# A transformer block on one core: the feed-forward output product moves behind the scores of the next step

### What does this kernel compute?

```python
q = x @ Wq + bq
kv = (x @ Wdown + bdown) @ Wup + bup          # 512 -> 128 -> 1024, then k, v
...
att = jnp.einsum('bthd,btgd->bthg', q, k) / jnp.sqrt(jnp.float32(Dh))
att = jax.nn.softmax(att, axis=-1)
out = jnp.einsum('bthg,btgd->bthd', att, v)
...
return out @ Wout + bout
...
# feed-forward: 512 -> 64, 16 hidden units for each of the 64, summed back to 64 -> 512
s = jnp.einsum('btd,dm->btm', x, Win) + bin_
h = jax.nn.relu(s[..., None] * W1 + b1)
g = jnp.einsum('btmh,mh->btm', h, W2) + b2
out = jnp.einsum('btm,md->btd', g, Wout) + bout
...
x = x + attention(layernorm(x))
x = x + feed_forward(layernorm(x))
```

### What was edited?

In step s TensorE goes from the heads product directly to the scores of the next step, and the feed-forward output product of block s-4 comes behind those scores, ahead of the latent product. The waits of the scores now stand ahead of the last matmul of the heads product. VectorE does the output addition of block s-4 at the start of step s, ahead of the centring of the scores, and SyncE stores that block at the start of step s. The tail, which ends the pipeline for the last three blocks, gets the addition, the product and the store of one block more.

```diff
--- before.py
+++ after.py
@@ -329,6 +329,10 @@
         def _(sp):
             def step(s, par):
 
+                if live(s - 4):
+                    wait_block(sp, out_summed, TILES, s - 4)
+                    sp.dma_start(out_blocks[s - 4], out_tok[par][:, :, :]).then_inc(stored[par], 16)
+
                 if live(s - 2):
                     wait_block(sp, o_moved, 16, s - 2)
                     wait_block(sp, oT_split, TILES, s - 3)
@@ -358,9 +362,6 @@
                     wait_block(sp, o_in, 16 * QUAD, s - 2)
                     sp.dma_start(o_dram, o_quad[:, :, :, :, :].rearrange("p q c t d -> p (q c t d)")).then_inc(o_moved, 16)
 
-                if live(s - 3):
-                    wait_block(sp, out_summed, TILES, s - 3)
-                    sp.dma_start(out_blocks[s - 3], out_tok[1 - par][:, :, :]).then_inc(stored[1 - par], 16)
 
             sp.dma_start(x_tok[0][:, :, :], x_blocks[0]).then_inc(x_in[0], 16)
             def weight_in(i, raw, src):
@@ -401,6 +402,8 @@
 
             def tail(d, e, f):
 
+                wait_block(sp, out_summed, TILES, d - 1)
+                sp.dma_start(out_blocks[d - 1], out_tok[0][:, :, :]).then_inc(stored[0], 16)
                 wait_block(sp, o_moved, 16, e)
                 wait_block(sp, oT_split, TILES, d)
                 for head in range(QUAD):
@@ -980,6 +983,8 @@
                     return
                 if at(s, 3):
                     dve.wait_ge(tables_in, 16 * TABLE_DMAS)
+                if live(s - 4):
+                    add_out(s - 4, par)
                 if live(s - 1):
                     center_scores(s - 1)
                 if live(s - 3):
@@ -1013,9 +1018,6 @@
                     ln2_aggregate(s - 2)
                 if live(s + 1):
                     split_lo(s + 1, xT_hi, xT[HI], xT[LO], xT_split, BANK_XT)
-                if live(s - 3):
-                    add_out(s - 3, 1 - par)
-
             def x2T_lo_half(b, i, bank):
 
                 wait_half(x2T_hi, b, i)
@@ -1055,6 +1057,7 @@
             def tail(d, e, f):
 
                 center_scores(f)
+                add_out(d - 1, 0)
                 x2T_lo_half(d, 0, BANK_OT)
                 sum_exps(f)
                 invert_sums(f)
@@ -1254,7 +1257,7 @@
                                                 start=(n + c == 0), stop=(n == 2 and c == KC - 1))
                 last.then_inc(y_done, 1)
 
-            def head_outputs(b):
+            def head_outputs(b, waits_of_next=None):
 
                 wait_block(pe, vrows_turned, TILES, b)
                 wait_bank(pe, (v_turned, TILES, b + 1), (o_evacuated, TILES, b - 1))
@@ -1262,21 +1265,21 @@
                 for t in range(TILES):
                     for pair in range(PAIRS):
                         for quad in range(QUAD):
+                            if waits_of_next and (t, pair, quad) == (TILES - 1, PAIRS - 1, QUAD - 1):
+                                waits_of_next()
                             rows = slice(DH * quad, DH * quad + DH)
                             last = nc.tensor.matmul(
                                 ps[rows, BANK_O + t, :].rearrange("p (c r o h) -> p c r o h", c=C, o=2, h=H)[:, :, pair],
                                 v_rows[:, t, quad, pair, :], p_diag[:, :, :, t, quad, pair, :], start=True, stop=True)
                     last.then_inc(o_done, 1)
 
-            def ffn_output(b, waits_of_next, *bank_users, g_sb=g_parts, bank=BANK_OT):
+            def ffn_output(b, *bank_users, g_sb=g_parts, bank=BANK_OT):
 
                 weights(b, W_2)
                 wait_block(pe, g_split, TILES, b)
                 wait_bank(pe, *bank_users)
                 for t in range(TILES):
                     for w in (HI, LO):
-                        if waits_of_next and (t, w) == (TILES - 1, LO):
-                            waits_of_next()
                         last = nc.tensor.matmul(ps[:, bank + t, :], g_sb[:, t, :], w2o[w][:, :],
                                                 start=(w == HI), stop=(w == LO))
                     last.then_inc(f2_done, 1)
@@ -1309,6 +1312,8 @@
                     return
                 if live(s - 1):
                     scores(s - 1)
+                if live(s - 4):
+                    ffn_output(s - 4)
                 if live(s):
                     latent(s)
                 if live(s - 3):
@@ -1329,15 +1334,12 @@
                 if live(s + 1):
                     xT_transposes(s + 1)
                 if live(s - 1):
-                    head_outputs(s - 1)
-                if live(s - 3):
-                    ffn_output(s - 3, (lambda: scores_waits(s)) if live(s) else None)
-                elif live(s):
-                    scores_waits(s)
+                    head_outputs(s - 1, (lambda: scores_waits(s)) if live(s) else None)
 
             def tail(d, e, f):
 
                 scores(f)
+                ffn_output(d - 1)
                 x2T_transposes(d, out_tok[1], BANK_OT, (out_summed, TILES, d - 1))
                 ffn_input(d, (k_turned, TILES, f), (s_ready, 1, d - 1))
                 out_product(e, 0, (s_centered, TILES, f))
@@ -1357,13 +1359,13 @@
                 x2T_transposes(e, out_tok[0], BANK_O)
                 hidden_sums(d, (x2T_split, 2, d))
                 ffn_input(e, (s_ready, 1, d))
-                ffn_output(d, None)
+                ffn_output(d)
                 x2T_transposes(f, last_xn2, BANK_S, (x1_ready, TILES, f))
                 ffn_input(f, (s_ready, 1, e))
                 hidden_sums(e, (out_summed, TILES, d))
                 hidden_sums(f, (x2T_split, 2, e), h_sb=last_h, bank=BANK_O)
-                ffn_output(e, None)
-                ffn_output(f, None, g_sb=last_g, bank=BANK_O)
+                ffn_output(e)
+                ffn_output(f, g_sb=last_g, bank=BANK_O)
 
             pe.wait_ge(consts_set, 7)
             xT_transposes(0)
```

### What does the profiler show before the change?

The page is one execution under the profiler, slowest core; times in us unless marked ns, Lnnn a source line. Parts: engine busy times, 40 slices in busy tenths (PEclk is TensorE's granted clock), DMA queues, the critical chain, the costliest instruction groups (busy, mean ns, idle before and its releaser), DMA issues.

```text
span 847.0 us, 26414 instructions
## 1 busy us (share of the span) xinstructions
PE 809.3 (96%) x10504; PEld 682.8 (81%) x10504; DVE 684.2 (81%) x1026; ACT 545.2 (64%) x1142; POOL 617.7 (73%) x587
## 2 busy tenths in 40 slices
PE   3889999999999999999999999999999999999795
PEld 3667888888888888888888888888888888888674
DVE  5788888888788888788888878888878888887856
ACT  5556666677666667667666766666776666675343
POOL 4688787777778777778777777877777887776831
PEclk9999999999999999999999999999999999999999
DMA  8444443444443454453345444335444334534401
GB/s 239 136 139 135 129 132 114 149 157 139 152 130 118 111 161 140 151 154 110 113 138 160 135 152 134 113 110 161 143 148 155 114 116 129 161 112 130 136 14 75
DMA packets 58597, 113.16 MB, mean 134 GB/s; under 512 B 15936, under 2 KB 32320, under 8 KB 58560
## 3 DMA queue, kind: packets, MB, share of 16 engines
q1 hardware_dynamic: 58064, 111.86, 43.4%
q10 hardware_dynamic: 496, 0.79, 0.4%
HBM read 54.41 MB, written 33.03 MB: 103 GB/s over the span
## 4 chain that ended last, share of the span: by engine, by line
PE 89%; DVE 5%; POOL 2%; ACT 1%; DMA 1%; issue 1%; SPq 0%; ACTq 0%; DVEq 0%; POOLq 0%
PE ps L1253 20%; PE ps L1190 20%; PE ps L1233 10%; PE ps L1219 7%; PE ps L1266 7%; PE ps L1135 7%; PE ps L1201 5%; PE ps L1173 5%; PE ps L1159 5%; PE ps L1280 4%; DMA x_tok<-in_L_attn_x_dram 1%; DVE k_col L835 0%; DVE v_col L835 0%; DVE h_ffn L1043 0%; POOL v_col L466 0%
## 5 line engine op out<-in xcount | busy, mean ns | idle before, releaser
L674 ACT ACTIVATE h_ffn<-s_ffn,b_col,w_col 128x256 f32<-128x256 f32 x244 | 126.7, 590 | 4.8 <-issue 2.1
L511 POOL TENSOR_TENSOR prob<-prob,p_rsum 128x512 f32<-128x512 f32 x64 | 66.6, 1061 | 84.8 <-DVE p_rsum L892 84.8
L717 ACT ACTIVATE g_parts<-ps,b_col 64x128 fp32r<-64x128 f32 x62 | 22.5, 362 | 140.4 <-PE ps L1219 139.7
L520 POOL TENSOR_TENSOR oT_lo<-o_heads,oT_hi 128x512 fp32r<-128x512 f32 x60 | 76.6, 1300 | 42.2 <-ACT oT_hi L622 42.2
L835 DVE STREAM_TRANSPOSE k_col<-ps 128x512 f32<-128x512 f32 x64 | 64.0, 1078 | 24.3 <-PE ps L1233 24.3
L466 POOL TENSOR_TENSOR q_col<-q_col,bq_col 128x1024 f32<-128x1024 f32 x32 | 77.2, 2413 | 5.4 <-DVE q_col L835 5.4
L466 POOL TENSOR_TENSOR k_col<-k_col,bk_col 128x1024 f32<-128x1024 f32 x32 | 77.5, 2421 | 0.6 <-DVE k_col L835 0.6
L466 POOL TENSOR_TENSOR v_col<-v_col,bv_col 128x1024 f32<-128x1024 f32 x32 | 77.1, 2409 | 0.4 <-DVE v_col L835 0.4
L529 POOL TENSOR_TENSOR x_res<-x_res,bo_row 128x1024 f32<-128x1024 f32 x32 | 76.9, 2402 | 0.0
L537 POOL TENSOR_TENSOR x1b<-x,bo_row 128x1024 f32<-128x1024 f32 x31 | 74.0, 2388 | 0.0
L1190 PE MATMUL ps<-wq_hi,xT_hi 128*128 128x512 f32 x256 | 72.0, 403 | 0.1
(11 more groups left out here) (155 smaller groups left out, 2131.8 us busy)
## 6 DMA issues: line engine op xcount, KB each, us to landing
x_tok<-in_L_attn_x_dram SPq DMA_DIRECT2D x32, 512.0 KB, 4.3
x_res<-in_L_attn_x_dram SPq DMA_DIRECT2D x32, 512.0 KB, 5.0
k_diag<-k_col SPq DMA_DIRECT2D x126, 128.0 KB, 2.4
o_dram<-o_quad SPq DMA_DIRECT2D x31, 512.0 KB, 2.7
o_heads<-o_dram SPq DMA_DIRECT2D x124, 128.0 KB, 3.0
out_dram<-out_tok SPq DMA_DIRECT2D x31, 512.0 KB, 3.4
p_diag<-pT SPq DMA_DIRECT2D x248, 32.0 KB, 1.9
h_ffn<-in_L_attn_Wq_dram SPq DMA_DIRECT2D x1, 1024.0 KB, 9.3
```

The costliest lines, as they stand in the source:

```text
L511: nc.gpsimd.tensor_tensor(prob[:, t], prob[:, t], p_rsum[:, t, :].unsqueeze(2).to_broadcast([P, QUAD * R, H]), ALU.mult).then_inc(p_ready, 1)
L520: nc.gpsimd.tensor_tensor(of_tile(oT[LO], t), o_heads[:, :, :, t, :], of_tile(oT[HI], t).bitcast(F32), ALU.subtract).then_inc(oT_split, 1)
L674: last = nc.scalar.activation(h_sb[:, n, :], s_sb[:, :], ACT.Relu, bias=b1_col[:, n:n + 1], scale=w1_col[:, n:n + 1])
```

### How long did it take before?

| what | value |
|---|---|
| time, median of 3 (lowest to highest) | 851.09 us (850.13 to 852.35) |
| the profiled execution: its time, its span | 848.84 us, 847.0 us |
| TensorE matmul busy | 809.3 us (96%) |
| TensorE weight load busy | 682.8 us (81%) |
| VectorE busy | 684.2 us (81%) |
| ScalarE busy | 545.2 us (64%) |
| GpSimd busy | 617.7 us (73%) |
| granted TensorE clock, mean | 0.996 |
| chain that ended last | TensorE 89%, VectorE 5%, GpSimd 2% |

### What was predicted before the run?

TensorE, busy 96% of the span, was taken to bound the kernel. Each of 28 steps would grow by 0.05 to 0.2 us, plus 0.1 for a costlier hand-over: 1.5 to 9 us, likeliest 5, giving 856 us (848 to 862).

### Did it help?

The kernel now needs 0.98% more time.

The changed kernel takes 859.5 us (median; 858.15 to 861.83), against 851.52 us for the kernel before on the same chip: a ratio of 1.0098, with a 95% interval of 1.0072 to 1.0125. It is slower by about 8 us.

The account below looks back on a forecast made before the run.

Parts of the forecast that it names:

- its order alone would get shorter: From first score to query product, TensorE alone would need about 4.6 us instead of 4.82, some 0.1 to 0.3 less.
- the query product would then wait for the centring: In each step, centring follows the addition; query product free at S + 4.96, hand-over about S + 5.05, TensorE waiting some 0.4 us.
- a step would grow by 0.05 to 0.2 us: Loop step of 24.98 us: 0.2 longer if scores start where the output product did, 0.05 if 0.15 earlier.
- these steps are the whole sum: Over 28 steps, the longer step, with 0.1 us more for a costlier hand-over, adds 1.5 to 9 us, likeliest 5.
- The strongest way to the other side: Scores start 0.2 us earlier, addition runs sooner, TensorE never waits: 0.2 to 0.3 us saved a step, about 844 us; faster 0.19.

### Why was the prediction right in direction and range, and where its sum failed?

The change costs 8.0 us, 0.98% (0.72 to 1.25%). The cause is in two places of about equal weight. In the loop TensorE lost 4.5 us: the query product of each step now waits for VectorE, which adds the output ahead of the centring. Against the kernel with half of that addition, where it does not wait, this costs 0.3 us a step, more than the 0.21 us which TensorE's shorter order saves; two halts inside the scores, in code that runs for the first time, add 2 us. At the end of the kernel 4.7 us were lost, because the transposes of the tail wait 3.0 us for the addition that was moved there, behind one more halt of 1 us. With the changed loop and the old end the kernel was 0.75% slower than before, with the old loop and the changed end 0.51%.

- **That TensorE bounds the kernel and that its order alone would get shorter, by 0.1 to 0.3 us a step.** Right. With the addition cut to half its columns TensorE no longer waited, and a step took 24.77 us instead of 24.98. The Trainium skill says, in "TensorEngine Tiling (Array Packing)", section "Tiling Modes", that a change of the tiling mode drains TensorE. The trace agrees: the weight loads stand idle 0.20 us between the heads product (tiles of 128 by 32) and the scores (64 by 32), as much as between the heads product and a full-size product before. Of the borders of a step the change removed only the one of 0.36 us, between a full-size product and the scores.
- **That the query product would then wait for the centring, which stands behind the addition; free at 4.96 us behind the first score and started at 5.05.** Right in mechanism and close in size: the centring's half was over after 4.86 us and the product started after 4.92 (and 4.84 in the steps between). I had added the lengths of the operations; behind each other on VectorE they overlap by about 0.1 us.
- **That a step would grow by 0.05 to 0.2 us.** Right: 25.03 and 25.12 us by turns instead of 24.98, 0.1 us a step and 2.5 us in all.
- **That these steps are the whole sum, 1.5 to 9 us, likeliest 5.** Here the step failed. At the measured 0.1 us a step the loop's steady turns give 2.5 us, and the rest of the 8 came from terms that the sum did not have. It left out the tail, where the same three moves were made. There the addition stands behind the centring, not ahead of it, and the transposes that follow the scores need the bank which it reads; with the addition put first in the tail they started 1.9 us earlier. The lines before the change show what hangs there: the last block's feed-forward input product came 7.5 us behind its first score, with TensorE idle 4.7 us of that for VectorE, so each delay of that chain is paid in full. It also left out the halts inside the scores. That 859.5 us is inside the range of 848 to 862 is therefore partly luck: more than half of the 8 us come from terms that I had not counted.
- **The strongest way to the other side, no wait of TensorE and 0.2 to 0.3 us saved in each step.** It did not come, but the saving itself exists: with half of the addition the loop was 3.8 us faster than before, and the longer end took it all back (849.88 us, against 849.85 for the kernel before beside it).

**Why the scores halt.** The traces tie each halt to a transfer of instructions. Inside the scores of the six kernels the weight loads stop 15 times for more than 0.1 us, and each time they go on 1.2 to 1.5 us behind the end of a transfer of 16,384 bytes on one queue of instructions. The Trainium skill, "Advanced Engine Details and Errata", section "ISA Cache", tells of lines of 16 KB that hold 256 instructions. The size of the transfers agrees. In the changed kernel these transfers end at 125.29, 175.78 and 803.61 us, and the loads go on at 126.74, 177.04 and 804.87. Of its 26 transfers on that queue none falls between 195 and 753 us, while the loop repeats, and there no scores halt. With the output product ahead of the scores (three stops, in the kernel before and with the old end) the transfer starts 0.8 to 1.4 us ahead of the first score, and the loads stop for 0.1 to 0.3 us. With the heads product directly ahead, in step 5 and in the tail, it starts between 0.24 us ahead of the first score and 0.27 us behind it, and they stop for 1.2 to 1.7 us. The four stops in the loop's first turn lie between these (0.4 to 1.3 us).

So TensorE very likely waits there for its own instructions, and the moved output product had given the transfer about 1 us of time. These are times that go together; no run changed the transfers alone. Nor does each first pass of the new order halt: the changed kernel has no such stop in steps 2 to 4, 6, 30 and 31. That the transfers of these steps are needed at other instructions than the scores is not shown.

### What carries over to other kernels?

When work moves from the end of a step to the start of the next one, ask on every engine what now stands behind it: here 0.2 us of TensorE were saved, and 1.3 us of VectorE came into the chain between two products. Then count the first and the last steps apart from the loop, since a chain without other work around it pays each delay in full: four microseconds in one tail weighed more than 27 steps of 0.1. And cut two traces at equal work before comparing them, or the noise of the start is taken for the change. Where an engine halts and the profile names no releaser, look for a transfer of instructions that ends shortly before.

### What did the runs show of the hardware that I had not expected?

Scores of tiny tiles, 128 weight loads and matmuls in 1.4 us, halted for 1.0 to 1.5 us behind 121 or 122 of the 128, in step 5 and in the tail, when 64 small matmuls stood directly ahead of them. When the four full-size matmuls of the output product, about 1 us, stood between, the loads stopped at nearly the same place for 0.1 to 0.3 us. Each of these stops ended 1.2 to 1.5 us behind the end of a transfer of instructions. Borders between two sizes of small tiles cost as much idle time of the weight loads (0.20 us) as those from a small to the full size. And a wait of 3.0 us in the tail cost more than itself: the transposes behind it ran in 1.94 us at a granted clock of 0.50 (1.2 GHz), and in 1.06 us at the full clock where the wait was 1.08 us. Of these 0.9 us the next wait took back 0.4 (4.11 us instead of 4.54).
